# Local attention: joining of the rotated halves and key scaling one round later, squares between two groups of exponentials

### Which function is being tuned?

```python
for l in range(2):
    h = shift_token(x)
    q, k, v = jnp.split(h @ wqkv, 3, axis=-1)          # 8 heads of 64
    q = l2norm(q) * q_scale
    k = l2norm(k) * k_scale
    q = q * cos * scale + rotate_half(q) * sin * scale  # the rotation
    k = k * cos / scale + rotate_half(k) * sin / scale
    # each window of 64 queries sees its own window and the one before
    sim = jnp.where(mask, -max, einsum('bhwid,bhwjd->bhwij', q * 8, k))
    o = einsum('bhwij,bhwjd->bhwid', softmax(sim), v)
    x = x + o @ wo
    ...                                                 # a GEGLU layer follows
```

### What does the change do?

The add that joins the two rotated products and the scaling of the keys leave the end of the rotation and become a function of their own, called a round later, after the division. The multiplications that read PSUM are called right behind it, with an explicit wait for the squares, and ahead of the residual sum; the norms come last in the round. On ACT the exponentials are split into the four of the even heads and the four of the odd heads, and the squares and the copy of the transposed output are put between them.

```diff
-                def exponentials(i):
+                def exponentials(i, par):
                     sl = i % 2
                     if i >= 2:
                         act.wait_ge(pt_full, 2 * i - 2)
-                    for par in range(2):
-                        act.wait_ge(shift_ready, 2 * i + par + 1)
-                        for j in range(PAIRS):
...
+                    act.wait_ge(shift_ready, 2 * i + par + 1)
+                    for j in range(PAIRS):
...
                     if exists(i + 1):
-                        exponentials(i + 1)
+                        exponentials(i + 1, 0)
                     if exists(i + 3):
                         square(i + 3)
                     if exists(i):
                         copy_ot(i)
+                    if exists(i + 1):
+                        exponentials(i + 1, 1)
                     if exists(i + 2):
                         copy_qkt(i + 2)
                         copy_v(i + 2)
...
                 def rotate_straight(i):
                     sl = i % 2
                     proj = qk_ps[:].rearrange("p a (h d) -> p a h d", d=WD)
+                    dve.wait_ge(squared, i + 1)
                     nc.vector.tensor_tensor(rot_a[:, sl].rearrange("p a (h d) -> p a h d", d=WD), proj,
                                             factor(i, 0, 0, WD), ALU.mult).then_inc(rotated, 1)
...
                     nc.vector.tensor_tensor(part[:, :, :, half:WD], proj[:, :, :, 0:half], factor(i, 2, half, WD),
                                             ALU.mult).then_inc(rotated, 1)
+
+                def unit_keys(i):
+                    sl = i % 2
                     dve.wait_ge(rotated, i * 4 + 3)
                     if i >= 2:
                         dve.wait_ge(t_full, i - 1)
...
                         tops(i + 1)
                     if exists(i):
                         normalise(i)
+                    if exists(i + 2):
+                        unit_keys(i + 2)
                     if exists(i + 3):
-                        norms(i + 3)
                         rotate_straight(i + 3)
+                        rotate_across(i + 3)
                     if exists(i):
                         store(i)
                     if exists(i + 3):
-                        rotate_across(i + 3)
+                        norms(i + 3)
```

More of the change, by code:

```diff
@@ L2180, in exponentials @@
                         act.wait_ge(pt_full, 2 * i - 2)
-                    for par in range(2):
-                        act.wait_ge(shift_ready, 2 * i + par + 1)
-                        for j in range(PAIRS):
[L2184 to L2187, removed]
+                    act.wait_ge(shift_ready, 2 * i + par + 1)
+                    for j in range(PAIRS):
+                        h = 2 * j + par
+                        e = nc.scalar.activation(ex[:, sl, par, j], sv_ps[:, sl, par, j * P:j * P + P], ACT.Exp,
+                                                 scale=rnorm[:, sl, h:h + 1], bias=shift[:, sl, par, j:j + 1])
+                    e.then_inc(ex_ready, 1)
                 def copy_pt(i):
```

### What did one profiled run look like?

The page is one execution under the profiler, slowest core; times in us unless marked ns, Lnnn a source line. Parts: engine busy times, 40 slices in busy tenths (PEclk is TensorE's granted clock), DMA queues, the critical chain, the costliest instruction groups (busy, mean ns, idle before and its releaser), DMA issues. The chain is left out here.

```text
span 3142.0 us, 49654 instructions
## 1 busy us (share of the span) xinstructions
PE 2364.8 (75%) x18408; PEld 1478.0 (47%) x18408; DVE 1985.7 (63%) x3133; ACT 1267.8 (40%) x2537; POOL 1156.8 (37%) x981
## 2 busy tenths in 40 slices
PE   5776777778677777856878888869588667767886
PEld 2665455543355553312222222458536467725764
DVE  4997777753577773347777677334347554538993
ACT  1001566653366663214655565446113436511111
POOL 2663444430244440013131311172522053429990
PEclk7998999998899997958896888779679869967996
DMA  1001200000000000020211110132300023110000
GB/s 37 1 1 36 67 2 1 1 8 0 31 2 1 1 1 8 6 70 12 62 43 46 50 37 12 48 111 83 101 2 2 8 109 106 58 29 1 1 1 28
DMA packets 92915, 96.19 MB, mean 31 GB/s; under 512 B 14178, under 2 KB 74498, under 8 KB 91658
## 3 DMA queue, kind: packets, MB, share of 16 engines
q1 hardware_dynamic: 62026, 65.15, 7.0%
q0 software_dynamic: 8192, 16.79, 1.6%
q10 hardware_dynamic: 22464, 11.14, 1.2%
HBM read 52.88 MB, written 39.78 MB: 29 GB/s over the span
## 5 line engine op out<-in xcount | busy, mean ns | idle before, releaser
L481 ACT ACTIVATE a_pr<-a_st 128x512 f32<-128x512 f32 (+1 forms) x512 | 266.9, 576 | 231.2 <-PE a_st L373 229.6
L604 DVE TENSOR_REDUCE a_tops<-a_ab 128x8 f32<-128x1024 f32 (+1 forms) x240 | 262.4, 1147 | 128.5 <-PE a_ab L280 125.1
L791 PE MATMUL a_ct_ps<-a_ident,a_pv 128*128 128x128 f32 x2048 | 281.2, 303 | 77.4 <-DVE a_pv L906 77.4
L791 PEld LDWEIGHTS a_ct_ps<-a_ident,a_pv 128*128 128x128 f32 x2048 | 269.4, 216 | 107.0 <-DVE a_pv L906 104.8
L2257 POOL TENSOR_TENSOR f0w_rnorm<-f0w_clipped,f0w_minus_half 128x16 f32<-128x16 f32 x64 | 185.5, 2899 | 333.8 <-DVE f0w_clipped L2281 333.7
L2185 ACT ACTIVATE f0w_ex<-f0w_sv_ps,f0w_shift,f0w_rnorm 128x128 f32<-128x128 f32 x512 | 185.4, 467 | 206.0 <-DVE f0w_shift L2317 206.0
L280 PE MATMUL a_ab<-a_kx,a_qx 48*128 48x128 bf16 (+3 forms) x1152 | 160.1, 313 | 110.6 <-DVE a_tops L604 46.0
L373 PE MATMUL a_st<-a_qx,a_kx 51*128 51x512 bf16 (+3 forms) x768 | 205.8, 372 | 3.1 <-ACT a_pr L481 1.8
L389 PE MATMUL a_ob<-a_pr,a_vq 128*32 128x512 f32 (+3 forms) x1536 | 197.9, 592 | 10.6 <-ACT a_osum L455 10.0
L1267 ACT ACTIVATE f_wc<-f_wall 128x772 f32 x170 | 143.6, 847 | 153.3 <-PE f_y_ps L1213 150.9
L1203 PE MATMUL f_h_ps<-f_xT,f_wc 128*128 128x128 f32 x1360 | 191.9, 288 | 6.3 <-DVE f_xT L1401 6.3
(11 more groups left out here) (321 smaller groups left out, 5330.5 us busy)
## 6 DMA issues: line engine op xcount, KB each, us to landing
a_stacked<-a_part SPq DMA_DIRECT2D x48, 256.0 KB, 3.7
f_xin<-slots_x SPq DMA_DIRECT2D x38, 256.0 KB, 3.2
slots_y<-f_y ACTq DMA_DIRECT2D x38, 256.0 KB, 2.3
f_wall<-in_f_wall SPq DMA_DIRECT2D x2, 3088.0 KB, 11.0
a_kx<-a_stacked SPq DMA_DIRECT2D x32, 192.0 KB, 3.6
a_qx<-a_stacked SPq DMA_DIRECT2D x32, 192.0 KB, 4.7
slots_x<-f0w_zeros SPq DMA_DIRECT2D x1, 3008.0 KB, 16.4
slots_x<-f0w_zeros SPq DMA_DIRECT2D x2, 1216.0 KB, 11.7
```

Of the source, the lines that this page charges most:

```text
L481: nc.scalar.activation(pr[:, i % PRS, e, at:CH], st[:, n % STB, 0:CH - at], ACT.Exp, scale=SCALE8).then_inc(exp_done, 1)
L604: nc.vector.tensor_reduce(out, ab[:, sl, :, 0:cols].rearrange("p j (a n) -> p j a n", n=P), AX.X, ALU.max).then_inc(ab_read["dve"], 1)
L791: mm = nc.tensor.matmul(ct_ps[:, 0:P], pv[:, i % 2, g].rearrange("p h d -> p (h d)"), ident[:], start=g == 0, stop=g == HEADS - 1)
```

### What were the times without the change?

| what | value |
|---|---|
| time, median of 3 runs | 3154.26 us (3149.56 to 3157.22) |
| the profiled execution: its own time, its span | 3143.76 us, 3142.0 us |
| busy in the span: PE, DVE, ACT, POOL | 75%, 63%, 40%, 37% |
| first and last start of the joining add (L2300), 64 instructions | 320.6 us, 1171.1 us |
| busy from 340 to 660 us (first layer): PE, DVE, ACT, POOL | 254.12, 248.49, 197.56, 158.77 us |
| busy from 850 to 1160 us (second layer): PE, DVE, ACT, POOL | 246.90, 239.75, 194.56, 153.56 us |
| granted TensorE clock in both stretches | 1.00 |

### What was expected?

The prediction took a DVE-ACT ring to bound local attention at 11.06 us a round, and PE's list next at about 10 us. Some 63 rounds at 1.05 us gave 3154 - 66 = 3088 us, range 3064 to 3118 us.

### Faster or slower?

The edit saved 2.7% of the run time.

The changed kernel takes 3069.53 us (median of 4 runs, 3065.36 to 3072.76) against 3153.93 us before (4 runs, 3149.56 to 3157.22): a ratio of 0.9732, 95% interval 0.9713 to 0.9752, or 84 us less. The profiled executions have spans of 3070.9 us after and 3142.0 us before.

The account below looks back on a forecast made before the run.

Parts of the forecast that it names:

- idle DVE time would be filled by the join and the scaling: Local attention, DVE: join and scaling (1.22 + 0.98 us) go into the idle 2.29 us before the norms; no work removed.
- both parts share in the gain: Local attention: join and scaling fill DVE's idle time, and squares start after four exponentials instead of eight; no separate gains given.
- the next limit is PE's own list: Local attention: PE's ordered list sets the round next, 8.88 us of work plus remaining waits; about 10 us a round.
- 1.1 us of waits: PE's list: estimated waits before output transposes and for key transposes awaiting scaling, 1.1 us together against 2.18 us before.
- the join costs 1.22 us where it is put: DVE: the moved join was counted at 1.22 us, beside 0.98 us for the scaling, within DVE's idle 2.29 us.
- POOL's late power could stall the scaling: Next round's key scaling waits for POOL's 2.90 us power; 1.3 us short means 11.3 us rounds, about 3170 us; slower: 0.04.
- about 1.4 us of slack: Counted time left between POOL's power, started after the late norms, and the next round's key scaling: about 1.4 us.
- 66 us for 63 rounds at 1.05 us: Local attention in two layers: each of some 63 full rounds falls by about 1.05 us, 66 us in all.

### Why was the prediction right, and where it was not?

The main cause: before the change a ring of DVE and ACT set the round at 11.06 us; a ring is a chain of waits that comes back one round later to where it began. The maxima released eight exponentials and the squares on ACT, DVE waited 2.29 us for the squares, and norms, rotation, join and key scaling had to run before the next maxima. The gain came from shortening this ring, and either part of the change does so by enough. DVE's new order takes the join and the scaling off it: with that order alone (ACT as before) the kernel took 3070.25 us at 9.87 us a round, and another ring set the round. ACT's new order releases the squares earlier: with it alone (DVE as before) DVE's wait fell to 0.90 us and the kernel took 3066.32 us at 9.91 us a round, still set by the old ring. With both it took 3069.53 us at 9.87 us, against 3153.93 us before. The two parts do not add up.

- *That idle DVE time would be filled by the join and the scaling, at unchanged work:* right. The wait for the squares went from 2.29 us to nothing, and PE's busy time in the stage is the same (660.82 and 660.34 us).
- *That both parts share in the gain:* the prediction named both and never asked what one is worth without the other. Either alone gives all of it; the four exponentials moved behind the squares add nothing measurable to DVE's new order.
- *That the next limit is PE's own list, 8.88 us and 1.1 us of waits, so a round of about 10 us:* the size held (8.81 us busy in a round of 9.87, so 1.06 us of waits), in part by luck, and the name was too narrow. The 1.1 us were an estimate without a sum. All of the 1.06 us stands before the transposes of the rotated halves (0.76) and of the scaled keys (0.30), and part of it comes from a join and a scaling slowed by POOL's copies, which the prediction did not foresee. The round is closed by a ring through DVE's maxima, division, join and scaling (5.0 us) and PE's list from the key transposes to the next scores (4.8 us). When POOL's copies were held back until the scaling was written, join and scaling became 0.61 us shorter with no work taken from PE, and the round fell to 9.53 us and the kernel to 3044.62 us.
- *That the join costs 1.22 us where it is put:* wrong. Beside POOL's mixing copies it took 1.53 us, and the scaling 0.98 us, as before the change, where 0.69 would do. The norms at the end of the round start POOL's power late, and the copies behind it fall onto the join. With the norms put back to the front the join took 1.22 us again and the kernel 3044.03 us. The Trainium skill says in "SBUF — State Buffer", section "Who interferes with whom", that a VectorE instruction with two inputs in SBUF contends with a GpSimd instruction that reads SBUF; the trace agrees for the join and the scaling, by 0.31 and 0.29 us.
- *That POOL's late power could stall the scaling, with about 1.4 us of slack:* the slack was there, 1.78 us in the round read (the power ended at 460.71 us, the scaling began at 462.49, itself 0.3 us late by the slow join). POOL did cost time, but by its copies.
- *66 us for 63 rounds at 1.05 us:* the term was mis-sized. A round lost 1.19 us, and 64 of them make the 76.6 us by which the stage shrank in the trace. The medians differ by 84 us. Where the other 8 us come from is not shown: executions vary by more than that, the same code behind the local attention took 1974.20 us in one and 1985.50 in another, and the unchanged kernel's runs spread from 3137.92 to 3161.77 us.

### What carries over to other kernels?

Where an engine idles in each round of a software pipeline, follow the ring that holds the idle time and ask of each part of a change whether that ring is still the longest without it; two parts that both shorten the same ring need not add up. Here either gave the gain of both, because the next ring was only 1.2 us shorter than the old one. Moving work late in a round also moves what other engines do behind it: see what they then run beside. An instruction's duration is not a constant of the instruction; look whether its fastest instance in the trace is shorter than the usual one (here 0.69 against 0.98 us for the key scaling).

### What did the runs show of the hardware that was not expected?

In these traces the join and the scaling on DVE and the copies on POOL delay each other, and the one that starts first keeps nearly its own time. The mixing copy of 64x512 took 0.60 us where DVE had no such instruction beside it. In the changed kernel the copy that started inside the join (461.43) took 1.49 us and ended 0.47 us after the join, while the join, started behind another copy, took 1.53 in place of 1.22 us. In the kernel before, the join started first (474.13) and kept its 1.22 us, and the copy that started inside it took 1.30 us; a small product of two SBUF operands on DVE, started just behind a copy, took 0.41 us:

```profile
474.52 1.30 POOL L2246 COPY f0w_vmix<-f0w_v 64x512 f32<-64x512 f32 x1
...
477.00 0.40 POOL L2237 COPY f0w_kt<-f0w_kt 128x256 f32<-128x256 f32 x1 [0.16 <-POOL f0w_vmix L2249]
477.01 0.41 DVE L2317 TENSOR_TENSOR f0w_shift<-f0w_ntop,f0w_rnorm 128x4 f32<-128x4 f32 x1
```

POOL's power, by contrast, did not delay DVE in the two places read. In the changed kernel it ran for 2.90 us (457.81 to 460.71), and the small product under it (459.19) took its usual 0.16 us. In the kernel before, the join started 0.33 us ahead of the power's end (474.13 against 474.46) and took 1.22 us. The Trainium skill's page "SBUF — State Buffer", section "Who interferes with whom", calls the shared port pair an exclusive lock and says that the order of issue decides who blocks; the copies agree with that, the power does not. Why the power differs is not shown.
